# One transfer per half to spread the gates, and VectorE instead of GpSimd for the low parts of the last layer's weights

## The chip, the cores and the metric

The kernel runs on one core of one Trainium2 chip. The metric is the device time of one execution in microseconds (us). Before the change it is 415.8 us, the median of three runs (415.63 to 419.34).

## The reference

Four blocks follow one another on 2 x 512 rows of width 128, each after a layer norm. The last one, in which the change lies, computes all of 160 experts for every row and weighs them by gates of which 8 per row are not zero:

```python
x = x + _L0_xattn_ref(ctx_1024, _layernorm(x), ...)
x = x + _L0_ffn_ref(_layernorm(x), ...)
x = x + _L1_xattn_ref(_layernorm(x), ctx_1024, ctx_1024, ...)
x = x + _L1_ffn_ref(_layernorm(x), ...)

def _L1_ffn_ref(hidden_states, router_w, expert_bias, w_gate, w_down, w_gate_shared, w_down_shared):
    # NUM_EXPERTS, TOP_K, HIDDEN, INTER = 160, 8, 128, 64
    logits = x @ router_w.T + expert_bias[None, :]
    probs = jax.nn.sigmoid(logits)
    top_w, top_idx = jax.lax.top_k(probs, TOP_K)
    top_w = top_w / (jnp.sum(top_w, axis=-1, keepdims=True) + 1e-09) * 2.5
    combine = jnp.zeros((T, NUM_EXPERTS)).at[jnp.arange(T)[:, None], top_idx].set(top_w)
    h1 = jax.nn.silu(jnp.einsum('th,eih->eti', x, w_gate))
    h1w = h1 * combine.T[:, :, None]
    routed = jnp.einsum('eti,ehi->th', h1w, w_down)
    shared = jax.nn.silu(x @ w_gate_shared.T) @ w_down_shared.T
    return routed + shared
```

## The kernel before

Products are made of a high and a low part in fp32r: each product of two matrices is three matmuls of 128x512 (high by high, high by low, low by high; lines 1305 to 1307, function `three`). A low part is the full value minus its high part.

The last layer runs in 20 rounds of 8 experts (`ROUNDS1`). A round has four units (`PER1`): for each half of the rows (512 rows, `half`) two pairs of blocks, where a block of 128 partitions holds two experts of 64. So there are 80 units w. For each unit TensorE makes two "ups" (`up1`, 6 matmuls), ScalarE applies silu to them (`silu1`, line 873), VectorE multiplies by the gates (`weigh1`, line 1261, 128x1024), ScalarE makes the high part of that (`high1`, line 879), VectorE the low part (`low1`, line 1265), and TensorE makes two "downs" (`down1`, 6 matmuls) into an accumulator. TensorE is ahead with the ups by 7 units (`LEAD1`) and by somewhat less later. VectorE goes through the units two at a time: weigh, weigh, low, low. Such a step of two units is called k below, k = w / 2, and a round is two steps.

**The gates.** In the rounds with r % 4 = 0 TensorE spreads the gates over the partitions by small matmuls (line 1666). In the other 15 rounds they come by DMA: the gates of 120 experts are stored once in `gate_dram` (line 505), and for each such round and half, 30 times in all, `spread_gates` (line 495) reads the rows of the 8 experts back, copying each to 64 partitions, into one of three buffers (`turned`, `more_room`, `gate`; the semaphores `l1_spread`). This is 1 MB in two transfers of 64 partitions each: a partition gets four runs of 512 numbers. A buffer is filled again when VectorE has used it.

**The weights.** For each round SyncE loads 512 KB into `raw` (line 481, two buffers). In the first five rounds (r = 0 to 4) GpSimd makes high and low parts of the up and down weights. From r = 5 (`SCALAR_FROM`) ScalarE makes the high parts (`high_ups`, line 888; `high_downs`, line 897) and GpSimd the low parts (`low_weights1`, lines 588 and 591, 128x512 each). The next load into the same `raw` waits until the low part of the down weights is made (`l1_down_split`).

**The order.** The order on each engine is written by hand. On SyncE's queue it is, round by round: the spread of half 0, the load for round r + 4, the spread of half 1. A transfer that waits holds up all behind it on this queue.

Of the kernel before, what the change touches and what calls it, by code (L numbers as in the profile page):

```python
# [4 lines left out]
F32 = mybir.dt.float32  # L5
# [6 lines left out]
P = 128  # L12
# [62 lines left out]
def build_program(nc, x, ctx, conv_w, conv_b, split_in, consts_in, rows_in, bqk_in, w0_in, sel0_in, w1_in, sel1_in, gate_dram,  # L75
# [6 lines left out]
    with stack:  # L82
# [364 lines left out]
        def _(sp):  # L447
# [35 lines left out]
            def spread_gates(r, half):  # L483
                n = spread_index(r, half)
                slot = n % NSPREAD
                if n >= NSPREAD:
                    sp.wait_ge(l1_hw, spread_units(n - NSPREAD))
                elif n == 0:
                    sp.wait_ge(parts1_ready, len(GATE_SETS))
                elif n == 1:  # L490
                    sp.wait_ge(combT1_psum, 1)
                rows_of = gate_dram.rearrange("(k g q i) t -> k q i g t", k=KT - 1, g=ROW_GROUPS, i=2)
                for i in range(2):
                    src = rows_of[r % KT - 1, r // KT, i, :, half * HALF:(half + 1) * HALF]
                    sp.dma_start(spread[slot][i * INTER:(i + 1) * INTER, :].rearrange("p (g t) -> p g t", g=ROW_GROUPS),
                                 src.unsqueeze(0).broadcast_to([INTER, ROW_GROUPS, HALF])).then_inc(l1_spread[slot], 16)

# [6 lines left out]
            sp.wait_ge(gate_rows_ready, 2)  # L504
            sp.dma_start(gate_dram, gate_rows[:, :]).then_inc(gate_rows_stored, 16)
            sp.wait_ge(gate_rows_stored, 16)
            for half in range(2):
# [15 lines left out]
        def _(pool):  # L523
# [48 lines left out]
            def split1(r):  # L572
# [7 lines left out]
                if r >= NDOWN:  # L580
                    pool.wait_ge(l1_down, PER1 * (r - NDOWN + 1))
                split_part(down_hi[r % NDOWN], down_lo[r % NDOWN], raw[r % 2][:, HALF:2 * HALF], HALF, l1_down_split,
                           2 * r)

            def low_weights1(r):

                pool.wait_ge(l1_up_hi, r - SCALAR_FROM + 1)
                pool.tensor_tensor(up_lo[r % NUP], raw[r % 2][:, 0:HALF], up_hi[r % NUP].bitcast(F32), ALU.subtract)\  # L588
                    .then_inc(l1_up_split, 2)
                pool.wait_ge(l1_down_hi, r - SCALAR_FROM + 1)  # L590
                pool.tensor_tensor(down_lo[r % NDOWN], raw[r % 2][:, HALF:2 * HALF], down_hi[r % NDOWN].bitcast(F32),  # L591
                                   ALU.subtract).then_inc(l1_down_split, 2)

# [93 lines left out]
            gate_rests()  # L687
            for r in range(NUP, ROUNDS1):
                (low_weights1 if r >= SCALAR_FROM else split1)(r)

# [237 lines left out]
        def _(dve):  # L928
# [319 lines left out]
            def weigh1(w):  # L1248
                dve.wait_ge(l1_silu, 2 * w + 2)
                r, half, pair = pairs_of(w)  # L1250
                if r % KT == 0:
                    dve.wait_ge(l1_gates, period_gates(w))
                    gates = psum[:, 2 + pair:4 + pair, :]
                else:
                    n = spread_index(r, half)
                    dve.wait_ge(l1_spread[n % NSPREAD], 32 * (n // NSPREAD + 1))
                    gates = by_part(spread[n % NSPREAD][:, pair * HALF:(pair + 2) * HALF])
                if w >= NHW:
                    dve.wait_ge(l1_hi, w + 1 - NHW)
                    dve.wait_ge(l1_lo, w + 1 - NHW)  # L1260
                dve.tensor_tensor(by_part(weighed[w % NHW]), by_part(silus[w % NSILU]), gates, ALU.mult).then_inc(l1_hw, 1)  # L1261

            def low1(w):
                dve.wait_ge(l1_hi, w + 1)
                dve.tensor_tensor(h1_lo[w % NH1], weighed[w % NHW], h1_hi[w % NH1].bitcast(F32), ALU.subtract)\  # L1265
                    .then_inc(l1_lo, 1)

            for w in range(0, UNITS1, 2):
                weigh1(w)
                weigh1(w + 1)  # L1270
                low1(w)
                if w == 0:
                    add_shared()
                low1(w + 1)
                if SUMS_AT <= w < SUMS_AT + NT:
                    sum_gates(w - SUMS_AT)
# [524 lines left out]
```

## Time and profile before

| what | us |
|---|---|
| median of three runs | 415.8 |
| time of the profiled execution | 417.55 |
| span of the profiled execution (first to last instruction) | 415.8 |
| TensorE busy | 387.0 |
| VectorE busy | 350.5 |
| ScalarE busy | 271.2 |
| GpSimd busy | 134.1 |
| start of the first spread of gates | 183.5 |

Busy time is a union: overlapping matmuls of one engine count once. PE is TensorE, PEld its weight loads, DVE is VectorE, ACT is ScalarE, POOL is GpSimd, SPq is SyncE's queue of DMA issues. The DMA share is the mean busy share of the core's 16 DMA engines.

### The profile page before, as it was taken

The page shows a single profiled execution, that of the slowest core. Times are in us where ns is not written, and L with a number is a line of the kernel's source. Part 1 is how long each engine was busy: PE and PEld are TensorE (multiplying, and loading weights), DVE is VectorE, ACT ScalarE, POOL GpSimd, SP SyncE. Part 2 cuts the span into 40 slices and gives each one's busy share as a digit, 9 for nine tenths or more (in the row PEclk, how much of TensorE's full clock was granted, in tenths as well). Part 3 has the DMA queues.
Part 4 walks back from the last instruction along what each step waited for, and adds up shares of the span by engine and source line. Part 5 has one row for each costly group of instructions (what it writes and reads, how often), then busy time and mean ns, then how long its engine had stood idle before and what let it go on. Part 6 is the DMA issues. An engine that isn't in the chain of part 4 may idle for free.

```text
span 415.8 us, 5445 instructions
## 1 busy us (share of the span) xinstructions
PE 387.0 (93%) x1740; PEld 284.8 (68%) x1740; DVE 350.5 (84%) x482; ACT 271.2 (65%) x418; POOL 134.1 (32%) x126
## 2 busy tenths in 40 slices
PE   0799999999799899999998999999999999999996
PEld 0687767676564346577876777778887788778884
DVE  2878878877895647887999999989999899999996
ACT  1652545554356664887866767788877787786772
POOL 3144456632012595341131133324322143320000
PEclk9989999999999999999999999999999999999999
DMA  6401111112012023029996698569896789981821
GB/s 186 155 2 38 38 41 38 38 57 101 1 25 52 2 102 103 0 79 218 220 223 169 150 226 210 129 151 196 195 203 161 167 196 225 210 166 51 188 66 51
DMA packets 26300, 50.20 MB, mean 121 GB/s; under 512 B 2447, under 2 KB 6567, under 8 KB 26271
## 3 DMA queue, kind: packets, MB, share of 16 engines
q1 hardware_dynamic: 24759, 47.99, 49.3%
q10 hardware_dynamic: 1512, 1.86, 1.5%
q8 instruction: 14, 0.23, 0.3%
q14 instruction: 15, 0.12, 0.1%
HBM read 48.04 MB, written 1.02 MB: 118 GB/s over the span
## 4 chain that ended last, share of the span: by engine, by line
PE 51%; DVE 20%; issue 15%; ACT 10%; ACTq 1%; DMA 1%; DVEq 0%; POOL 0%; POOLq 0%
PE psum L1305 14%; PE psum L1307 12%; PE psum L1306 12%; DVE hw L1261 5%; DVE values_room L1261 4%; DVE stacks L1265 3%; ACT par_hi L879 3%; ACT stacks L879 2%; PE psum L1508 2%; PE psum L1475 2%; PE psum L1315 2%; PE psum L1548 1%; DVE xn L951 1%; DVE stacks L1039 1%; DVE stats L939 1%
## 5 line engine op out<-in xcount | busy, mean ns | idle before, releaser
L1305 PE MATMUL psum<-xT_hi,w_hi 128*128 128x512 f32 x224 | 92.8, 414 | 2.0 <-ACT conv_x L873 1.3
L1307 PE MATMUL psum<-xT_hi,w_lo 128*128 128x512 f32 x224 | 89.3, 399 | 0.0
L1306 PE MATMUL psum<-xT_lo,w_hi 128*128 128x512 f32 x224 | 88.8, 396 | 0.0
L1265 DVE TENSOR_TENSOR stacks<-hw,stacks 128x1024 fp32r<-128x1024 f32 x40 | 58.4, 1460 | 5.2 <-ACT stacks L879 4.8
L588 POOL TENSOR_TENSOR w_lo<-raw,w_hi 128x512 fp32r<-128x512 f32 x15 | 25.4, 1697 | 112.0 <-ACT w_hi L888 112.0
L879 ACT ACTIVATE stacks<-hw 128x1024 fp32r<-128x1024 f32 x40 | 42.4, 1059 | 24.1 <-DVE hw L1261 24.1
L1305 PEld LDWEIGHTS psum<-xT_hi,w_hi 128*128 128x128 f32 x224 | 42.4, 189 | 20.6 <-issue 5.9
L1307 PEld LDWEIGHTS psum<-xT_hi,w_lo 128*128 128x128 f32 x224 | 42.4, 189 | 10.0
L1306 PEld LDWEIGHTS psum<-xT_lo,w_hi 128*128 128x128 f32 x224 | 42.7, 190 | 8.3
L1305 PE MATMUL psum<-stacks,h_all 128*128 128x512 f32 x96 | 38.3, 399 | 2.6 <-DVE stacks L1265 2.6
L1307 PE MATMUL psum<-stacks,h_all 128*128 128x512 f32 x96 | 37.8, 393 | 0.0
L1306 PE MATMUL psum<-stacks,h_all 128*128 128x512 f32 x96 | 37.7, 393 | 0.0
L555 POOL TENSOR_TENSOR w_hi<-raw,const 128x512 fp32r<-128x512 f32 (+1 forms) x21 | 22.9, 1091 | 43.7 <-DMA raw<-w_in 11.3
L591 POOL TENSOR_TENSOR h_all<-raw,h_all 128x512 fp32r<-128x512 f32 x12 | 22.9, 1908 | 20.3 <-ACT h_all L897 20.3
L1265 DVE TENSOR_TENSOR par_lo<-values_room,par_hi 128x1024 fp32r<-128x1024 f32 x20 | 24.5, 1225 | 3.9 <-ACT par_hi L879 3.9
L1265 DVE TENSOR_TENSOR stacks<-values_room,stacks 128x1024 fp32r<-128x1024 f32 x20 | 26.5, 1323 | 1.2 <-ACT stacks L879 1.2
L873 ACT ACTIVATE silu_more<-psum 128x512 f32<-128x512 f32 x40 | 23.4, 593 | 5.7 <-PE psum L1307 5.6
L879 ACT ACTIVATE stacks<-values_room 128x1024 fp32r<-128x1024 f32 x20 | 21.2, 1059 | 5.1 <-DVE values_room L1261 5.0
L1305 PEld LDWEIGHTS psum<-stacks,h_all 128*128 128x128 f32 x96 | 18.0, 188 | 9.4 <-issue 5.3
L558 POOL TENSOR_TENSOR w_lo<-raw,w_hi 128x512 fp32r<-128x512 f32 (+1 forms) x21 | 23.5, 1118 | 1.6
L813 ACT ACTIVATE gate<-psum 77x512 f32<-77x512 f32 x32 | 17.0, 591 | 6.9 <-PE psum L1548 6.7
L879 ACT ACTIVATE par_hi<-values_room 128x1024 fp32r<-128x1024 f32 x20 | 21.1, 1054 | 0.1
(269 smaller groups left out, 832.8 us busy)
## 6 DMA issues: line engine op xcount, KB each, us to landing
raw<-w_in SPq DMA_DIRECT2D x20, 512.0 KB, 4.5
turned<-gate_dram SPq DMA_DIRECT2D x20, 512.0 KB, 7.7
more_room<-gate_dram SPq DMA_DIRECT2D x20, 512.0 KB, 9.6
gate<-gate_dram SPq DMA_DIRECT2D x20, 512.0 KB, 11.4
raw<-w_in SPq DMA_DIRECT2D x8, 384.0 KB, 3.1
par<-split_in ACTq DMA_DIRECT2D x1, 528.0 KB, 8.6
resid<-x SPq DMA_DIRECT2D x1, 512.0 KB, 4.0
gate_dram<-gate_rows SPq DMA_DIRECT2D x1, 480.0 KB, 3.3
```

The source lines that it names most:

```text
L555: pool.tensor_tensor(high, full, const[:, ONES:ONES + 1].broadcast_to([P, width]), ALU.mult)\
L558: pool.tensor_tensor(low, full, high.bitcast(F32), ALU.subtract).then_inc(done, 1)
L588: pool.tensor_tensor(up_lo[r % NUP], raw[r % 2][:, 0:HALF], up_hi[r % NUP].bitcast(F32), ALU.subtract)\
L591: pool.tensor_tensor(down_lo[r % NDOWN], raw[r % 2][:, HALF:2 * HALF], down_hi[r % NDOWN].bitcast(F32), ALU.subtract).then_inc(l1_down_spl ...
L813: act.activation(exps[:, i % NE, :], bank[head_bank(i)][0:C, :], ACT.Exp, scale=SCALE).then_inc(exp_done, 1)
L873: act.activation(silus[w % NSILU][:, i * HALF:(i + 1) * HALF], bank[up_place[h][0]], ACT.Silu).then_inc(l1_silu, 1)
L879: act.activation(h1_hi[w % NH1], weighed[w % NHW], ACT.Copy).then_inc(l1_hi, 1)
L1261: dve.tensor_tensor(by_part(weighed[w % NHW]), by_part(silus[w % NSILU]), gates, ALU.mult).then_inc(l1_hw, 1)
L1265: dve.tensor_tensor(h1_lo[w % NH1], weighed[w % NHW], h1_hi[w % NH1].bitcast(F32), ALU.subtract)\
L1305: mm(dst, wh, rh, start=start, stop=False)
L1306: mm(dst, wh, rl, start=False, stop=False)
L1307: return mm(dst, wl, rh, start=False, stop=stop)
```

## The change

1. `gate_dram` has the shape (2, 120, 512) instead of (120, 1024), and is stored by two transfers, one per half. The experts are put in another order on the host (`by_place`), so that the gates of the four blocks of a spread lie behind one another. A spread is then one transfer: its source is two runs of 2048 numbers, each repeated 64 times, its destination is all 128 partitions with 2048 numbers each. VectorE waits for 16 instead of 32 on the semaphore.
2. GpSimd's `low_weights1` is gone. VectorE makes the low parts for r = 5 to 19, in `low_ups` and `low_downs`, after the second low part of a step.

```diff
-                rows_of = gate_dram.rearrange("(k g q i) t -> k q i g t", k=KT - 1, g=ROW_GROUPS, i=2)
-                for i in range(2):
-                    src = rows_of[r % KT - 1, r // KT, i, :, half * HALF:(half + 1) * HALF]
-                    sp.dma_start(spread[slot][i * INTER:(i + 1) * INTER, :].rearrange("p (g t) -> p g t", g=ROW_GROUPS),
-                                 src.unsqueeze(0).broadcast_to([INTER, ROW_GROUPS, HALF])).then_inc(l1_spread[slot], 16)
+                rows_of = gate_dram.rearrange("h (k q i g) t -> h k q i (g t)", k=KT - 1, i=2, g=ROW_GROUPS)
+                src = rows_of[half, r % KT - 1, r // KT, :, :]
+                sp.dma_start(spread[slot][:, :], src.unsqueeze(1).broadcast_to([2, INTER, ROW_GROUPS * HALF])).then_inc(l1_spread[slot], 16)
...
-            sp.dma_start(gate_dram, gate_rows[:, :]).then_inc(gate_rows_stored, 16)
-            sp.wait_ge(gate_rows_stored, 16)
+            for half in range(2):
+                sp.dma_start(gate_dram[half, :, :], gate_rows[:, half * HALF:(half + 1) * HALF]).then_inc(gate_rows_stored, 16)
+            sp.wait_ge(gate_rows_stored, 32)
...
-            def low_weights1(r):
-
-                pool.wait_ge(l1_up_hi, r - SCALAR_FROM + 1)
-                pool.tensor_tensor(up_lo[r % NUP], raw[r % 2][:, 0:HALF], up_hi[r % NUP].bitcast(F32), ALU.subtract)\
-                    .then_inc(l1_up_split, 2)
-                pool.wait_ge(l1_down_hi, r - SCALAR_FROM + 1)
-                pool.tensor_tensor(down_lo[r % NDOWN], raw[r % 2][:, HALF:2 * HALF], down_hi[r % NDOWN].bitcast(F32),
-                                   ALU.subtract).then_inc(l1_down_split, 2)
...
-            for r in range(NUP, ROUNDS1):
-                (low_weights1 if r >= SCALAR_FROM else split1)(r)
+            for r in range(NUP, SCALAR_FROM):
+                split1(r)
...
-                    dve.wait_ge(l1_spread[n % NSPREAD], 32 * (n // NSPREAD + 1))
+                    dve.wait_ge(l1_spread[n % NSPREAD], 16 * (n // NSPREAD + 1))
...
+            def low_ups(k):
+                for h in range(ups_before(k), ups_before(k + 1)):
+                    r, i = divmod(h + 1 - HIGH_UPS_LATER, 2 * PER1)
+                    r += NUP - 1
+                    if i == 0 and SCALAR_FROM <= r < ROUNDS1:
+                        dve.wait_ge(l1_up_hi, r - SCALAR_FROM + 1)
+                        dve.wait_ge(l1_up_split, 2 * r)
+                        dve.tensor_tensor(up_lo[r % NUP], raw[r % 2][:, 0:HALF], up_hi[r % NUP].bitcast(F32), ALU.subtract)\
+                            .then_inc(l1_up_split, 2)
+
+            def low_downs(k):
+                r, i = divmod(2 * k - 2, PER1)
+                r += NDOWN - 1
+                if i == 0 and SCALAR_FROM <= r < ROUNDS1:
+                    dve.wait_ge(l1_down_hi, r - SCALAR_FROM + 1)
+                    dve.wait_ge(l1_down_split, 2 * r)
+                    dve.tensor_tensor(down_lo[r % NDOWN], raw[r % 2][:, HALF:2 * HALF], down_hi[r % NDOWN].bitcast(F32),
+                                      ALU.subtract).then_inc(l1_down_split, 2)
...
                 low1(w + 1)
+                if w > 0:
+                    low_ups(w // 2 - 1)
+                    low_downs(w // 2 - 1)
...
-    gate_dram = nc.dram_tensor("gate_dram", (KE, B * T), F32, kind="Internal").ap()
+    gate_dram = nc.dram_tensor("gate_dram", (2, KE, HALF), F32, kind="Internal").ap()
```

On SyncE's queue, from the store of the gates on, before the change (`turned`, `more_room` and `gate` are the three buffers of the spread, the last numbers are the shape of the destination):

```order
L505 DMA gate_dram<-gate_rows 120x1024
L495 DMA turned<-gate_dram 64x4x512 x2
L495 DMA more_room<-gate_dram 64x4x512 x2
L495 DMA gate<-gate_dram 64x4x512 x2
L481 DMA raw<-w_in 128x1024
L495 DMA turned<-gate_dram 64x4x512 x2
```

The same place after the change:

```order
L504 DMA gate_dram<-gate_rows 120x512 x2
L494 DMA turned<-gate_dram 128x1x2048
L494 DMA more_room<-gate_dram 128x1x2048
L494 DMA gate<-gate_dram 128x1x2048
L481 DMA raw<-w_in 128x1024
L494 DMA turned<-gate_dram 128x1x2048
```

The loads stand where they stood, and each pair of spreads has become one transfer over 128 partitions.

On VectorE, one round in the middle of the layer before the change (lines 1261 are the weighings, 1265 the low parts of the weighed units):

```order
L1261 TENSOR_TENSOR hw<-silu_out,gate 128x1024
L1261 TENSOR_TENSOR values_room<-gated,gate 128x1024
L1265 TENSOR_TENSOR stacks<-hw,stacks 128x1024
L1265 TENSOR_TENSOR stacks<-values_room,stacks 128x1024
L1261 TENSOR_TENSOR hw<-conv_x,turned 128x1024
L1261 TENSOR_TENSOR values_room<-addend,turned 128x1024
L1265 TENSOR_TENSOR stacks<-hw,stacks 128x1024
L1265 TENSOR_TENSOR par_lo<-values_room,par_hi 128x1024
```

The same place after the change:

```order
L1251 TENSOR_TENSOR hw<-silu_out,gate 128x1024
L1251 TENSOR_TENSOR values_room<-gated,gate 128x1024
L1255 TENSOR_TENSOR stacks<-hw,stacks 128x1024
L1255 TENSOR_TENSOR stacks<-values_room,stacks 128x1024
L1265 TENSOR_TENSOR w_lo<-raw,w_hi 128x512
L1274 TENSOR_TENSOR h_all<-raw,h_all 128x512
L1251 TENSOR_TENSOR hw<-conv_x,turned 128x1024
L1251 TENSOR_TENSOR values_room<-addend,turned 128x1024
L1255 TENSOR_TENSOR stacks<-hw,stacks 128x1024
L1255 TENSOR_TENSOR par_lo<-values_room,par_hi 128x1024
```

Two instructions of half the width have come in behind every second step; GpSimd's list ends after round 4.

## Rows read from the trace of the kernel before

**Rows 1.** The page: span, and busy time of each engine with its instructions.

```profile
span 415.8 us, 5445 instructions
PE 387.0 (93%) x1740; PEld 284.8 (68%) x1740; DVE 350.5 (84%) x482; ACT 271.2 (65%) x418; POOL 134.1 (32%) x126
```

**Rows 2.** Stretches: length, busy time of each engine, clock, DMA share, GB/s.

```profile
core 0: us, PE busy (x) PEld busy (x) DVE busy (x) ACT busy (x) POOL busy (x), PEclk, DMA share, GB/s
26.00:30.00 4.00, 4.00 (x15) 3.46 (x16) 3.61 (x7) 1.87 (x2) 3.60 (x3) 0.62 0.02 4
100.00:102.00 2.00, 2.00 (x11) 1.58 (x10) 1.25 (x2) 0.79 (x1) 0.00 (x0) 1.00 0.49 201
200.00:210.00 10.00, 10.00 (x45) 8.10 (x44) 9.80 (x8) 7.78 (x12) 3.85 (x2) 1.00 1.05 220
```

**Rows 3.** The same view of another stretch, with one load of weights only.

```profile
162.00:164.00 2.00, 2.00 (x15) 1.70 (x15) 1.80 (x6) 0.13 (x1) 0.00 (x0) 1.00 0.72 262
```

**Rows 4.** TensorE in order of time: start, duration, at low and at full clock.

```profile
28.80 0.63 PE L1305 MATMUL psum<-xT_hi,w_hi 128*128 128x512 f32 x1
29.23 0.63 PE L1306 MATMUL psum<-xT_lo,w_hi 128*128 128x512 f32 x1
...
303.95 0.39 PE L1305 MATMUL psum<-xT_hi,w_hi 128*128 128x512 f32 x1
304.18 0.39 PE L1306 MATMUL psum<-xT_lo,w_hi 128*128 128x512 f32 x1
```

**Rows 5.** VectorE in order of time over one round.

```profile
296.98 1.22 DVE L1261 TENSOR_TENSOR hw<-silu_out,gate 128x1024 f32<-128x1024 f32 x1
298.12 2.32 DVE L1261 TENSOR_TENSOR values_room<-gated,gate 128x1024 f32<-128x1024 f32 x1
300.36 2.31 DVE L1265 TENSOR_TENSOR stacks<-hw,stacks 128x1024 fp32r<-128x1024 f32 x1
...
303.73 1.21 DVE L1261 TENSOR_TENSOR hw<-conv_x,turned 128x1024 f32<-128x1024 f32 x1
...
308.65 1.22 DVE L1261 TENSOR_TENSOR hw<-xn,more_room 128x1024 f32<-128x1024 f32 x1
```

**Rows 6.** GpSimd in order of time in the same round.

```profile
297.74 1.62 POOL L588 TENSOR_TENSOR w_lo<-raw,w_hi 128x512 fp32r<-128x512 f32 x1 [6.67 <-ACT w_hi L888]
299.31 2.28 POOL L591 TENSOR_TENSOR h_all<-raw,h_all 128x512 fp32r<-128x512 f32 x1
```

**Rows 7.** TensorE's waits from 196 us to the end: total, times, longest.

```profile
PE psum L1305 <- DVE stacks L1265: 3.0, 6, 0.9
PE psum L1305 <- ACT addend L873: 0.5, 1, 0.5
```

**Rows 8.** Groups of VectorE: busy, mean ns; the 512-wide one from 104 to 108 us.

```profile
L1265 DVE TENSOR_TENSOR stacks<-hw,stacks 128x1024 fp32r<-128x1024 f32 x37 | 54.7, 1479 | 1.9 <-ACT stacks L879 1.5
...
L1039 DVE TENSOR_TENSOR stacks<-addend,stacks 128x512 fp32r<-128x512 f32 x2 | 1.3, 688 | 0.1
```

**Rows 9.** The page: DMA issues, KB each, median us to landing.

```profile
raw<-w_in SPq DMA_DIRECT2D x20, 512.0 KB, 4.5
turned<-gate_dram SPq DMA_DIRECT2D x20, 512.0 KB, 7.7
...
gate<-gate_dram SPq DMA_DIRECT2D x20, 512.0 KB, 11.4
```

**Rows 10.** SyncE's queue in order of time: first spreads.

```profile
183.54 1.33 SPq L495 DMA_DIRECT2D turned<-gate_dram  x2
...
189.26 0.66 SPq L481 DMA_DIRECT2D raw<-w_in  x1
```

**Rows 11.** VectorE in order of time at the end: the last step and the last output.

```profile
404.25 1.22 DVE L1261 TENSOR_TENSOR hw<-silu_more,gate 128x1024 f32<-128x1024 f32 x1
...
412.35 1.13 DVE L1282 SCALAR_TENSOR_TENSOR resid<-psum,scale,resid 128x128 f32<-128x128 f32 x4 [0.20 <-PE psum L1715]
```

More of the change, by code:

```diff
@@ L1755, with by_place @@
                            axis=2)
-    gate = arr(L1_ffn_w_gate).reshape(KT, ROW_GROUPS, EC // 2, 2, INTER, P).transpose(2, 0, 5, 1, 3, 4)\
-        .reshape(ROUNDS1, P, ROW_GROUPS * P)
-    down = arr(L1_ffn_w_down).reshape(KT, ROW_GROUPS, EC // 2, 2, P, INTER).transpose(2, 0, 3, 5, 1, 4)\
-        .reshape(ROUNDS1, P, ROW_GROUPS * P)
+    def by_place(w):
+        blocks = w.reshape((KT, BLOCK) + w.shape[1:])
+        first = blocks[0:1].reshape((1, ROW_GROUPS, EC // 2, 2) + w.shape[1:])
+        rest = blocks[1:KT].reshape((KT - 1, EC // 2, 2, ROW_GROUPS) + w.shape[1:]).transpose(0, 3, 1, 2, 4, 5)
+        return np.concatenate([first, rest], axis=0)
+    gate = by_place(arr(L1_ffn_w_gate)).transpose(2, 0, 5, 1, 3, 4).reshape(ROUNDS1, P, ROW_GROUPS * P)
+    down = by_place(arr(L1_ffn_w_down)).transpose(2, 0, 3, 5, 1, 4).reshape(ROUNDS1, P, ROW_GROUPS * P)
     w1_in = np.concatenate([gate, down], axis=2)
```

## The prediction, made before the changed kernel was run

> **What bounds the kernel now.** I read the busy times first. TensorE is busy 387.0 of 415.8 us, VectorE 350.5 [rows 1]. The reader is to see that TensorE has 29 us of idle time in all, some of it before the last layer, so no edit of the last layer can win much. Next the stretches: from 200 to 210 us TensorE is busy 10.00 of 10.00 us and VectorE 9.80 [rows 2]. Matmuls at full clock start 0.23 us apart (303.95, 304.18) [rows 4]; a step k has 24 of them, 5.5 us, a round 11.1. The waits say what TensorE still lacks: from 196 us on it waits 3.0 us in six places for VectorE's low parts and 0.5 us once for ScalarE [rows 7]. That is the most that a relieved VectorE can give.
>
> VectorE is close behind. The first step of the round shown takes it 6.75 us (296.98 to 303.73), the second 4.92 (303.73 to 308.65), together 11.67 [rows 5]. The first holds operations of 2.32 and 2.31 us where the same ones take 1.21 in the second; GpSimd's two low parts run just then, from 297.74 to 301.59 [rows 6]. So GpSimd and VectorE slow each other, here by 1.8 us.
>
> Last the transfers, which are hidden today. In the spread-heavy stretch the DMA share is 1.05 at 220 GB/s, 13.1 GB/s for each of 16 engines; a load of weights alone runs at 201 GB/s with a share of 0.49, 25.6 GB/s per engine [rows 2], or 262 with 0.72, 22.7 [rows 3]. A half spread lands 7.7 to 11.4 us after its issue, a load 4.5 [rows 9]. No VectorE wait is put down to a transfer.
>
> **The change, part by part.**
>
> *Low parts on VectorE.* Added: 30 operations (15 rounds, two each) of 128x512. Such a one takes 0.69 us [rows 8]: 20.6 us. Removed: GpSimd's 30, and with them the slowing of VectorE: up to 1.8 us in each of 15 rounds, 27 us; the low parts of the units alone, 37 at 1479 ns instead of 1.22 us, are 9.6 us of it [rows 8]. The two nearly cancel. VectorE's round becomes 2 x 4.92 + 1.4 = 11.2 us, as long as TensorE's 11.1, and every fourth round TensorE has 8 more matmuls (1.8 us), in which VectorE catches up. So this edit alone is worth the waits that vanish, 0 to 3.5 us; I take 2.7, since sums of gates and new operations fall into the same steps late. What queues behind the new waits on VectorE is the next weighing; the high part it waits for was made a step before, so the wait is empty. SyncE's next load waits for the low part: it goes out about 4 us later, and with it the second spread, which is needed two steps (10 us) later. This is hidden only if a spread lands in under 10 us.
>
> *The store of the gates* in two transfers delays the first spread by one issue, 0.4 us: 183.54 becomes 183.9 [rows 10].
>
> *The spread.* Same bytes: 1,048,576 per half, 30 times. What changes is how the transfer is cut. Today both sides have 64 as their outermost count. Now the destination has 128, but the source is written as 2 rows, each repeated 64 times. [...] The unknown is the number of engines, and no row of before has a transfer whose sides differ. Its bounds are 16 (as the load in rows 2) and 2. I take 2, because it is what the written shape gives if the cutting follows shapes at all; nothing in the program asks for anything else.
>
> [...]
>
> With two engines at 25.6 GB/s a spread takes 1,048,576 / 51,200 = 20.5 us. The three buffers let the next spread be issued before the present one has landed (it needs the buffer of three before), and the load between waits for a step that lies one spread back, so the two engines never run dry. The loads of rounds 6 to 19 put 32 KB each on these two engines too: 14 x 1.28 = 17.9 us. Then the sum, against the profiled execution (span 415.8, which is also the median of the runs, though this execution's own time was 417.55):
>
> first issue 183.9 + 30 x 20.5 = 614.4 + loads 17.9 + 2 from the last byte to the wait's end (a load's 4.5 [rows 9] less its 2.6 us of transfer at 201 GB/s) = 818.2. The last spread is used by the last step, whose first weighing starts at 404.25 now, and the span ends at 415.8 [rows 11]: 11.6 us more, 829.8. TensorE, idle half the time, will probably be at the lower of its two clocks: matmuls then start 0.43 instead of 0.23 us apart (28.80, 29.23), with a granted clock of 0.62 in that stretch [rows 2, 4]. In a spread's 20.5 us 24 such matmuls (10.3 us) are hidden; the 12 or so of the tail cost 0.2 each, 2.4, with the transposes 3. **Sum: 833 us**, twice the present time. The gain of 2.7 is gone, as VectorE and TensorE wait for transfers nearly everywhere after 200 us. Only rounds with r % 4 = 0 run without a spread, and they are short of one transfer's time, so they hide under it.
>
> The bound from below: without the loads, the clock and the 2 us, and with packets a few per cent faster since a run is now 8 KB, 790. From above: 22.7 GB/s [rows 3] makes a spread 23.1 us and the loads 20.2, in all 914.
>
> [...]
>
> **The rivals.**
>
> *All sixteen engines, 413 us.* The transfer is cut along the 128 partitions. Then each engine writes its own partitions at the load's 25.6 GB/s instead of 13.1, a spread takes 2.6 + 2 us, and the later issue does no harm. The gain is the 2.7 us above. For it: the destination's shape, and the load with 128 partitions, which does reach this rate [rows 2]. Against it: the source's two rows. It decides from about 8 engines on: four rounds carry 6 spreads and 4 loads, 8.4 MB, in about 46 us, 182 GB/s, that is 7.1 engines at 25.6; with fewer, transfers set the time.
>
> *Sixteen engines, but VectorE becomes the bound, up to 434.* If the slow operations do not become fast when GpSimd is idle, the 20.6 us come on top: 436, less some of TensorE's 1.8 us of catching up per four rounds. Against it: the slow operations stand exactly beside GpSimd's [rows 5, 6]. It decides where a new operation costs over 1.0 us.
>
> *Two engines at today's spread rate, 1440 us.* If 13.1 GB/s is not due to two engines meeting at one destination but to the repeated source, a spread takes 40 us: 183.9 + 1200 + 35 + 2 + 14.6. Against it: the rate of the half spreads goes with a share of 1.05 for all 16 [rows 2], and two engines have far less company.
>
> **How the numbers follow.** Two engines at about the load's rate 0.81, two engines much slower 0.03, sixteen with the gain 0.12, sixteen with VectorE as the bound 0.04. The prediction is the first, 833. Its own bounds, 790 to 915, hold about 8 in 10 already, so the range stops there; the remaining 2 in 10 lie mainly near 413. One per cent (4.2 us) is about what a measurement of this kernel can tell from no change. Faster by over 1% needs more than every wait in rows 7: 0.02. Within 1%: 0.12. Slower: 0.86.
>
> **What would show it.** In the profile after: a mean DMA share of about 0.12 at some 50 GB/s from 200 us on; 20 us or more between the landings of spreads, and the issues on SyncE's queue 20 us apart; VectorE waiting for transfers into `turned`, `more_room` and `gate`, 9 to 15 us each time in 30 steps; low clock on TensorE. The step on VectorE is right if no operation of lines 1251 and 1255 takes 2.3 us after round 4 and those of lines 1265 and 1274 take 0.69. The prediction is wrong if the share is near 0.8 and a spread lands within 5 us.

## The result, and the profile after

The changed kernel takes 828.7 us (median of 4 runs, 827.80 to 831.12) against 416.9 us for the kernel before on the same chip; the ratio is 1.987, with a 95% interval of 1.976 to 1.999. The prediction was 833 us, in a range of 790 to 915. Its reason holds (the DMA share is 0.13 at 53 GB/s where only spreads run, that of two DMA engines in sixteen), but three of its numbers were off and partly cancelled, and what it said of the other cases was tested too, with one clear miss. Executions of one kernel differ (413.59 to 421.99 us with the low parts alone, 485.51 to 502.39 with four copies); in the experiments the ratios leave out those more than 1.5% above the fastest of their kernel, the medians keep them, and the profiled executions of two versions (the low parts alone, and four copies) are such ones, read for where they wait and at which rate, not for how long they take.

The page of the kernel after: span, busy times, then in 40 slices TensorE's busy tenths, its granted clock, the DMA share and GB/s. They answer to [rows 1].

```profile
span 829.3 us, 5417 instructions
PE 445.9 (54%) x1740; PEld 322.2 (39%) x1740; DVE 349.4 (42%) x512; ACT 269.0 (32%) x418; POOL 80.5 (10%) x96
PE   3999989997333328433326643334834333933323
PEclk9999999999666667766657957666956666966665
DMA  5011201301212122211112121211221211111111
GB/s 171 20 39 39 79 9 30 104 26 54 72 53 72 54 72 73 73 53 56 69 73 73 52 73 53 73 74 53 73 72 53 72 53 54 53 53 53 53 53 39
```

No engine is busy for more than 54% of the span, and once the spreads have started the DMA engines look idle too: a share of one or two tenths. That is the trap of this profile. Two engines that never rest are 2/16 = 0.125 of sixteen. The low share beside a GB/s that stays at 53 wherever no load of weights is under way shows a full pipe, not an empty one. From the eleventh slice on (about 207 us) TensorE is idle most of the time, and its granted clock lies at six or seven tenths in most slices. The first spread starts at 183.5 us, and the clock is still full from 184 to 200 us (1.00), where TensorE is busy 16.00 of 16 us.

Stretches of the kernel after, columns as in [rows 2], where the spread-heavy stretch had a share of 1.05 at 220 GB/s:

```profile
184.00:200.00 16.00, 16.00 (x74) 11.98 (x74) 8.34 (x9) 10.28 (x17) 0.00 (x0) 1.00 0.12 48
300.00:400.00 100.00, 42.59 (x145) 32.41 (x145) 34.63 (x33) 26.11 (x40) 0.00 (x0) 0.70 0.18 65
700.00:800.00 100.00, 48.07 (x175) 36.00 (x174) 36.99 (x49) 28.07 (x43) 0.00 (x0) 0.74 0.13 53
```

From 700 to 800 us there are spreads only. VectorE in order of time, the first weighing of each half that comes by DMA (the last brackets: how long VectorE had been idle, and what ended it):

```profile
206.22 1.23 DVE L1251 TENSOR_TENSOR hw<-xn,turned 128x1024 f32<-128x1024 f32 x1 [12.62 <-DMA turned<-gate_dram]
...
397.61 1.23 DVE L1251 TENSOR_TENSOR hw<-conv_x,turned 128x1024 f32<-128x1024 f32 x1 [15.97 <-issue]
...
417.42 1.22 DVE L1251 TENSOR_TENSOR hw<-xn,more_room 128x1024 f32<-128x1024 f32 x1 [14.81 <-DMA more_room<-gate_dram]
...
439.59 1.23 DVE L1251 TENSOR_TENSOR hw<-silu_more,gate 128x1024 f32<-128x1024 f32 x1 [15.96 <-issue]
...
795.14 1.23 DVE L1251 TENSOR_TENSOR hw<-xn,more_room 128x1024 f32<-128x1024 f32 x1 [14.81 <-DMA more_room<-gate_dram]
...
815.05 1.23 DVE L1251 TENSOR_TENSOR hw<-silu_more,gate 128x1024 f32<-128x1024 f32 x1 [14.91 <-DMA gate<-gate_dram]
...
825.94 1.13 DVE L1294 SCALAR_TENSOR_TENSOR resid<-psum,scale,resid 128x128 f32<-128x128 f32 x4 [0.21 <-PE psum L1727]
```

These starts are the clock of the kernel. Two of them with only a spread between lie 19.8 or 19.9 us apart (397.61 to 417.42, 795.14 to 815.05): 1,048,576 bytes in 19.9 us are 52.7 GB/s, 26.3 for each of two engines. Two with a load of weights between as well lie 22.2 us apart (417.42 to 439.59). Compare [rows 5], where weighings of one half and the next lay 5 to 7 us apart. For 14 of the 30 waits the trace names no releaser but "issue", and the page has no landing times for these spreads; the spacing is the same where it names the transfer.

The rest of VectorE's list, and SyncE's queue:

```profile
449.87 1.23 DVE L1255 TENSOR_TENSOR stacks<-values_room,stacks 128x1024 fp32r<-128x1024 f32 x1 [0.21 <-ACT stacks L869]
451.01 0.69 DVE L1265 TENSOR_TENSOR w_lo<-raw,w_hi 128x512 fp32r<-128x512 f32 x1
451.61 0.68 DVE L1274 TENSOR_TENSOR h_all<-raw,h_all 128x512 fp32r<-128x512 f32 x1
```

```profile
183.46 0.61 SPq L494 DMA_DIRECT2D turned<-gate_dram  x1
184.11 0.52 SPq L494 DMA_DIRECT2D more_room<-gate_dram  x1
184.68 17.12 SPq L494 DMA_DIRECT2D gate<-gate_dram  x1
201.84 19.53 SPq L481 DMA_DIRECT2D raw<-w_in  x1
```

The third spread takes 17.1 us to issue and the load behind it 19.5 us, while earlier spreads are under way: the first of them is weighed at 206.22 us. The 44 issues from here on take 288 us in all, 21 of them over 5 us each; for another 315 us the queue waits for VectorE's semaphores.

### The profile page after: what moved, and what is told of

Same layout as the page of the kernel before. It is cut to its first block, busy times and chain, and to the rows that moved or that the text cites. A ratio compares the mean times of both kernels' runs of the same rounds, so it can differ in the third digit from the quotient of the medians.

```text
span 829.3 us, 5417 instructions
## 1 busy us (share of the span) xinstructions
PE 445.9 (54%) x1740; PEld 322.2 (39%) x1740; DVE 349.4 (42%) x512; ACT 269.0 (32%) x418; POOL 80.5 (10%) x96
## 4 chain that ended last, share of the span: by engine, by line
DMA 32%; PE 20%; issue 16%; SPq 12%; another core or an unknown queue 8%; DVE 8%; ACT 3%; ACTq 1%; POOL 0%; DVEq 0%; POOLq 0%
DMA gate<-gate_dram 15%; DMA turned<-gate_dram 11%; SPq L481 10%; DMA more_room<-gate_dram 5%; PE psum L1317 5%; PE psum L1319 4%; PE psum L1318 4%; SPq L494 2%; DVE hw L1251 2%; PE psum L1520 1%; PE psum L1487 1%; PE psum L1327 1%; DVE h_all L1274 1%; PE psum L1560 1%
## 5 line engine op out<-in xcount | busy, mean ns | idle before, releaser
L1317 PE MATMUL psum<-stacks,h_all 128*128 128x512 f32 x96 | 50.5, 526 | 225.7 <-DVE stacks L1255 225.7
L1317 PE MATMUL psum<-xT_hi,w_hi 128*128 128x512 f32 x224 | 101.9, 455 | 62.1 <-ACT gated L863 45.3
L1318 PE MATMUL psum<-xT_lo,w_hi 128*128 128x512 f32 x224 | 96.7, 432 | 0.0
L1319 PE MATMUL psum<-xT_hi,w_lo 128*128 128x512 f32 x224 | 96.4, 430 | 0.0
L1317 PE MATMUL psum<-stacks,par_hi 128*128 128x512 f32 x24 | 13.1, 546 | 70.7 <-DVE stacks L1255 70.7
L1255 DVE TENSOR_TENSOR stacks<-hw,stacks 128x1024 fp32r<-128x1024 f32 x40 | 49.0, 1226 | 3.7 <-ACT stacks L869 3.6
L1318 PE MATMUL psum<-stacks,h_all 128*128 128x512 f32 x96 | 46.8, 487 | 0.0
L1319 PE MATMUL psum<-stacks,h_all 128*128 128x512 f32 x96 | 46.1, 480 | 0.0
L1251 DVE TENSOR_TENSOR hw<-silu_more,gate 128x1024 f32<-128x1024 f32 x5 | 6.1, 1225 | 78.2 <-issue 63.3
L1251 DVE TENSOR_TENSOR hw<-silu_more,more_room 128x1024 f32<-128x1024 f32 x5 | 6.1, 1226 | 77.5 <-issue 77.5
L1251 DVE TENSOR_TENSOR hw<-conv_x,turned 128x1024 f32<-128x1024 f32 x5 | 6.1, 1225 | 76.5 <-issue 62.0
L1251 DVE TENSOR_TENSOR hw<-silu_out,gate 128x1024 f32<-128x1024 f32 x5 | 6.1, 1225 | 74.6 <-DMA gate<-gate_dram 59.5
L554 POOL TENSOR_TENSOR w_hi<-raw,const 128x512 fp32r<-128x512 f32 (+1 forms) x21 | 22.9, 1092 | 43.7 <-DMA raw<-w_in 11.4
```

Of the source, the lines that this page charges most:

```text
L554: pool.tensor_tensor(high, full, const[:, ONES:ONES + 1].broadcast_to([P, width]), ALU.mult)\
L1317: mm(dst, wh, rh, start=start, stop=False)
L1318: mm(dst, wh, rl, start=False, stop=False)
L1319: return mm(dst, wl, rh, start=False, stop=stop)
```

## The experiments

The versions are named e1 to e12, at their results. Each was run beside the kernel before on the same chip, and its ratio is against that one's time (416.05, 416.45 and 416.43 us in three sittings). The span is also told from the first spread's issue on, because what lies ahead of it differs by up to 3.5 us between executions (in the kernel before: 415.8 - 183.5 = 232.3 us). The reference for the stretches is the kernel before:

```profile
200.00:225.00 25.00, 23.95 (x103) 18.87 (x102) 24.39 (x18) 16.91 (x25) 6.58 (x4) 1.00 1.00 223
275.00:370.00 95.00, 94.92 (x414) 74.20 (x413) 89.78 (x67) 76.03 (x117) 32.30 (x18) 1.00 0.88 190
```

### Which part of the change costs the time

The changed kernel with `low_weights1` put back on GpSimd, so that only the spread and the store of the gates differ from before:

```diff
-            for r in range(NUP, SCALAR_FROM):
-                split1(r)
+            for r in range(NUP, ROUNDS1):
+                (low_weights1 if r >= SCALAR_FROM else split1)(r)
```

> The spread as after the change (source of two rows outermost), the low parts left on GpSimd. Theory: the spread alone doubles the time, 829 us within 1%, DMA share near 0.13 where only spreads run, 30 spreads of 19.9 us. Rival (both parts are needed): well under 829 us.

Measured (e4): 830.2 us. The spread alone doubles the time, and who makes the low parts makes no difference under it. Its stretch from 300 to 400 us has the DMA share and the GB/s of the changed kernel:

```profile
300.00:400.00 100.00, 44.48 (x148) 34.01 (x149) 33.48 (x28) 28.84 (x44) 6.35 (x5) 0.70 0.18 65
```

### The source's outermost count

One transfer into all 128 partitions again, but with the source written so that the repetition is outermost. The two experts of a block then lie in alternate partitions, and the weights and the selecting matrix are laid out for that on the host:

```diff
-                sp.dma_start(spread[slot][:, :], src.unsqueeze(1).broadcast_to([2, INTER, ROW_GROUPS * HALF])).then_inc(l1_spread[slot], 16)
+                sp.dma_start(spread[slot][:, :], src.unsqueeze(0).broadcast_to([INTER, 2, ROW_GROUPS * HALF])).then_inc(l1_spread[slot], 16)
...
-    sel1_in[row, q, 0:INTER] = one
-    sel1_in[row + 1, q, INTER:P] = one
+    sel1_in[row, q, 0::2] = one
+    sel1_in[row + 1, q, 1::2] = one
```

> The spread is still one transfer into 128 partitions from two source rows of 8 KB, each read 64 times, but the source is written with 64 as its outermost count and the two rows inside; partitions take the two experts of a block in turn, and the weights and selectors are ordered to match. VectorE makes the low parts, as after the change. Theory (the engines are chosen by the outermost counts, 2 and 128 gave two engines): now 64 and 128 allow 16, a spread takes under 5 us, time 413 us (411 to 416), DMA share up to 0.6 in the last layer. Rival (two source rows read over and over are slow to read, however the transfer is written): time stays near 829 us. Rival (VectorE's new operations and the late loads set the time): between 420 and 436 us.

Measured (e1): 413.2 us, ratio 0.994 (0.991 to 0.996), 229.5 us from the first spread on (410.9 - 181.4). Two stretches, TensorE's waits from 184 to 410 us, and the landings of the spreads:

```profile
184.00:200.00 16.00, 16.00 (x67) 12.23 (x68) 12.33 (x12) 11.81 (x19) 0.00 (x0) 1.00 0.69 272
...
275.00:370.00 95.00, 95.00 (x420) 74.88 (x419) 89.08 (x88) 75.44 (x116) 0.00 (x0) 1.00 0.51 194
```

```profile
PE psum L1317 <- DVE stacks L1255: 1.2, 2, 1.0
```

```profile
turned<-gate_dram SPq DMA_DIRECT2D x10, 1024.0 KB, 6.0
more_room<-gate_dram SPq DMA_DIRECT2D x10, 1024.0 KB, 6.3
gate<-gate_dram SPq DMA_DIRECT2D x10, 1024.0 KB, 7.9
```

The bytes, the repetition and the destination are those of the changed kernel. Only the order of the source's two dimensions is another, and 272 GB/s at a share of 0.69 is 24.6 GB/s on each of 16 engines. So the doubling comes from the outermost count of 2. The spreads land somewhat later than the 5 us that were expected, which costs nothing here. This version is faster than both kernels.

The same spread with GpSimd's low parts:

> As the kernel with the 64 outermost in the source, but the low parts of the weights stay on GpSimd: one transfer on all engines alone, without the move to VectorE. Theory: the transfers were hidden before, so a faster spread is worth nothing, 415.8 us (414.5 to 417). If the move to VectorE is what gains, this one lies 1 to 3 us above the one with VectorE. Rival (the faster spreads themselves relieve VectorE or the clock): equally fast as with VectorE, 413 us.

Measured (e2): 416.5 us, ratio 1.001 (0.998 to 1.004). TensorE's wait is that of [rows 7], to the tenth:

```profile
PE psum L1304 <- DVE stacks L1264: 3.0, 6, 0.9
```

Its span from the first spread on is 232.4 us, that of the kernel before 232.3. Spreads that land in 6.1, 6.4 and 7.3 us (the medians of the three buffers) instead of 7.7, 9.6 and 11.4 are worth nothing by themselves. With this spread, all of the gain belongs to the low parts.

### The low parts alone

The kernel before with the second part of the change (the low parts on VectorE) and nothing else; of its edit only the calls are shown:

```diff
                 low1(w + 1)
+                if w > 0:
+                    low_ups(w // 2 - 1)
+                    low_downs(w // 2 - 1)
```

> The kernel before, with its two transfers of 64 partitions per spread, and only the low parts moved to VectorE. Theory: the doubling of the time is all in the spread, so this runs at 413 us (411 to 420). The second spread of a round is issued about 4 us later than before and its transfers take 8 to 11 us; if that is too late, VectorE waits for transfers 1 to 3 us in each of 12 rounds and the time is 420 to 440 us. Rival (the move to VectorE brings a wait that costs a large part of the 413 us): over 450 us.

Measured (e3): 417.1 us, ratio 1.001 (0.998 to 1.004), so no gain. One stretch, and VectorE at the start of the second half of a round:

```profile
275.00:370.00 95.00, 92.83 (x405) 72.63 (x404) 85.31 (x80) 72.54 (x112) 0.00 (x0) 0.99 0.88 185
```

```profile
263.55 1.23 DVE L1252 TENSOR_TENSOR hw<-xn,more_room 128x1024 f32<-128x1024 f32 x1 [0.87 <-DMA more_room<-gate_dram]
```

VectorE now comes to spreads that have not landed: 0.9 us here, 3.6 us in seven such places (five of them put down to "issue"), where the kernel before has one of 0.4. The explanation to be tested: the issue of the second spread stands behind the load, the load waits for the low part of the down weights, and that is now made later. For the test the load goes behind both spreads of a round:

```diff
                 for half in range(2):
                     if r % KT > 0:
                         spread_gates(r, half)
-                    if half == 0 and r + NUP < ROUNDS1:
-                        load_weights(r + NUP)
+                if r + NUP < ROUNDS1:
+                    load_weights(r + NUP)
```

> The kernel with two transfers of 64 partitions per spread and VectorE making the low parts, with one change: on SyncE's queue the load of weights stands behind both spreads of its round instead of between them. Theory (that version gained nothing because the load waits for VectorE's low part and holds up the second spread, whose transfer is slow): VectorE's waits for the spreads go and it runs at 413 us (412 to 415). Rival (the slow spreads themselves, at a DMA share of 1.05, take as long as they are needed in any order): 417 us, no change.

Measured (e7): 417.4 us, ratio 1.004 (1.001 to 1.006). The expectation was missed, though VectorE waits for no spread any more:

```profile
200.00:225.00 25.00, 21.74 (x93) 16.89 (x92) 20.68 (x20) 16.49 (x25) 0.00 (x0) 1.00 0.74 159
275.00:370.00 95.00, 95.00 (x418) 75.26 (x418) 88.82 (x84) 76.64 (x117) 0.00 (x0) 1.00 0.94 199
```

```profile
208.00 0.63 ACT L879 ACTIVATE w_hi<-raw 128x512 fp32r<-128x512 f32 x1 [3.93 <-DMA raw<-w_in]
```

TensorE is busy 95.00 of 95 us in the middle of the layer, but lost 3.3 us at its start, where the kernel before loses 1.1. The load of round 6, which the kernel before issues at 189.3 us [rows 10], went out at 195.7 and ScalarE waited 3.9 us for it. One wait was traded for another. So the next version moves the loads from that of round 7 on, and leaves that of round 6 in its place:

```diff
-                    if half == 0 and r + NUP < ROUNDS1:
+                    if half == (1 if r > 2 else 0) and r + NUP < ROUNDS1:
```

> The kernel before with the low parts on VectorE, the load moved behind both spreads from the load of round 7 on, that of round 6 left where it was (issued at about 190 us). Theory (the gain of the low parts on VectorE, 2.7 us, was lost first to late second spreads, then, with all loads moved, to the late load of round 6): neither wait is there, TensorE is busy 95.0 of 95 us from 275 to 370 us and 24.5 or more of 25 from 200 to 225 us, 412.5 to 414.5 us, ratio about 0.993. Rival (the two transfers per spread cost something else): 416 to 417.5 us.

Measured (e12): 413.1 us, ratio 0.993 (0.990 to 0.995), 229.4 us from the first spread on (411.2 - 181.85), as long as in the interleaved kernel.

```profile
200.00:225.00 25.00, 24.99 (x110) 19.24 (x109) 23.99 (x23) 19.15 (x29) 0.00 (x0) 1.00 0.85 189
...
275.00:370.00 95.00, 95.00 (x420) 74.88 (x419) 89.09 (x89) 75.39 (x115) 0.00 (x0) 1.00 0.86 190
```

The spread in one transfer is not needed for the gain. A line of order does as much. With the fast spread the order no longer counts:

> The interleaved kernel (one transfer of all 128 partitions, source cut 64 times outermost, low parts on VectorE, 413.2 us) with the load of weights behind both spreads of a round on SyncE's queue. Theory (with spreads that land in 6 to 8 us the order of load and second spread no longer matters in the middle; only the load of round 6 goes out 11 us later, at about 194.4 instead of 183.4 us): ScalarE waits for it up to 3 us at about 200 us, otherwise nothing changes; 413 to 415 us. Rival (the early load is part of the gain): above 416 us. Rival (the second spread is still late in the interleaved kernel): under 412 us.

Measured (e11): 412.5 us, ratio 0.992 (0.989 to 0.995), 229.5 us from the first spread on (413.0 - 183.46). TensorE is busy 25.00 of 25 us from 200 to 225 us, without a wait for the load of round 6, where up to 3 us had been allowed for. The loads land in 3.7 us (median) beside these spreads, and in 5.8 beside the slower ones of e7.

### Where the rate of the half spreads comes from

The changed layout with one run of 8 KB for each partition, but two transfers of 64 partitions:

```diff
-                sp.dma_start(spread[slot][:, :], src.unsqueeze(1).broadcast_to([2, INTER, ROW_GROUPS * HALF])).then_inc(l1_spread[slot], 16)
+                for i in range(2):
+                    sp.dma_start(spread[slot][i * INTER:(i + 1) * INTER, :],
+                                 src[i, :].unsqueeze(0).broadcast_to([INTER, ROW_GROUPS * HALF])).then_inc(l1_spread[slot], 16)
...
-                    dve.wait_ge(l1_spread[n % NSPREAD], 16 * (n // NSPREAD + 1))
+                    dve.wait_ge(l1_spread[n % NSPREAD], 32 * (n // NSPREAD + 1))
```

> Two transfers of 64 partitions per spread as before, but with the changed layout, so that a partition gets one run of 8 KB instead of four of 2 KB; VectorE makes the low parts, the load stands between the spreads. Theory (64 partitions at a time on all 16 engines are slow because two engines meet at one destination): landing stays near 10 us for each transfer and the time at 417 us. Rival (the short runs were slow): landing near 5 us, time 413 us.

Measured (e8): 416.8 us, ratio 1.002 (0.999 to 1.006).

```profile
275.00:370.00 95.00, 95.00 (x420) 74.88 (x419) 88.85 (x87) 75.55 (x116) 0.00 (x0) 1.00 0.85 195
```

195 GB/s at a share of 0.85 is 14.3 GB/s per engine with runs of 8 KB; the kernel before has 190 at 0.88, 13.5, with runs of 2 KB. The interleaved kernel has 23.8 in the same stretch. So it is not the length of the runs that halves the rate. What is left of the difference is the 64 partitions, and that the interleaved kernel reads two rows in turn; no run tells these two apart, and no trace shows whether two engines meet at one destination. Nor are 64 partitions the only cut at about half the rate: a transfer into all 128 runs at 14.0 GB/s per engine further down. This version has the loads where e3 has them. Its profiled execution, one of its fastest at 415.1 us, shows TensorE busy throughout and takes 230.1 us from the first spread on (413.3 - 183.25), so most of the gain is there. In this order a spread comes just in time or just too late, it seems, and that may differ between executions; why the median has no gain is not shown.

### Between 2 and 16 engines

The prediction said that 8 engines would be enough. To cut the source into more rows, the gates are stored several times (`COPIES`), and the one transfer reads a copy for each group of partitions:

```diff
-                rows_of = gate_dram.rearrange("h (k q i g) t -> h k q i (g t)", k=KT - 1, i=2, g=ROW_GROUPS)
+                rows_of = gate_dram.rearrange("h (k q i) c g t -> h k q (i c) (g t)", k=KT - 1, i=2)
                 src = rows_of[half, r % KT - 1, r // KT, :, :]
-                sp.dma_start(spread[slot][:, :], src.unsqueeze(1).broadcast_to([2, INTER, ROW_GROUPS * HALF])).then_inc(l1_spread[slot], 16)
+                sp.dma_start(spread[slot][:, :], src.unsqueeze(1).broadcast_to([2 * COPIES, INTER // COPIES, ROW_GROUPS * HALF]))\
+                    .then_inc(l1_spread[slot], 16)
...
```

Two copies, an outermost count of 4:

> As after the change, but every run of gates is stored twice, and a spread reads four source rows, each 32 times: outermost counts 4 and 128. VectorE makes the low parts. Theory (as many engines as the largest number up to 16 that divides both outermost counts): four engines, a spread takes half of 19.9 us, 9.95, so 30 of them 298 us; with the 34 us of loads and gaps and the start at 184 plus about 2 us for two more stores, and 14 us of tail, 525 to 540 us. Rival (the number of engines does not follow the source's count): 829 us, or 413.

Measured (e5): 568.4 us, above the 525 to 540 that were expected. Two weighings with only a spread between, and two stretches, the first with spreads only:

```profile
469.85 1.22 DVE L1255 TENSOR_TENSOR hw<-conv_x,turned 128x1024 f32<-128x1024 f32 x1 [6.17 <-issue]
479.81 1.23 DVE L1255 TENSOR_TENSOR hw<-xn,more_room 128x1024 f32<-128x1024 f32 x1 [4.96 <-DMA more_room<-gate_dram]
```

```profile
215.00:225.00 10.00, 6.60 (x22) 4.92 (x21) 4.80 (x4) 2.98 (x4) 0.00 (x0) 0.83 0.25 104
340.00:350.00 10.00, 10.00 (x41) 6.91 (x40) 7.56 (x8) 5.91 (x10) 0.00 (x0) 0.81 0.16 60
```

A spread by itself takes the 10 us of the expectation: a share of 0.25, four engines of 16, and 26.3 GB/s each. What the expectation lacked is idle time of the engines: about the rounds whose gates TensorE spreads, the share falls below 0.25, as in the second stretch. Four copies, a count of 8:

> As before it with four stored copies: outermost counts 8 and 128. Theory: eight engines, 5 us for a spread. Four rounds carry 6 spreads and 4 loads, about 30 + 5 us of transfer on the busiest engines in about 46 us, so the transfers are hidden again but for the start, where three spreads and the eight stores of about 1 to 2 us each come first: 415 to 425 us. Rival (an overhead per round keeps the transfers on the path): 440 us or more.

Measured (e6): 498.5 us (four executions, 485.5 to 502.4), far from the 415 to 425 that were expected even at its fastest. Four copies with each spread in four transfers of 32 partitions (some partitions then hold the gates of the pair's other expert; bytes and work are the same):

```diff
-                sp.dma_start(spread[slot][:, :], src.unsqueeze(1).broadcast_to([2 * COPIES, INTER // COPIES, ROW_GROUPS * HALF]))\
-                    .then_inc(l1_spread[slot], 16)
+                for s in range(4):
+                    sp.dma_start(spread[slot][s * 32:(s + 1) * 32, :], src.unsqueeze(1).broadcast_to([8, 4, ROW_GROUPS * HALF]))\
+                        .then_inc(l1_spread[slot], 16)
```

> The kernel with four stored copies and outermost counts of 8, but each spread written as four transfers of 32 partitions, whose source is the same 8 rows, each repeated 4 times (the gates of some partitions are then those of the pair's other expert, so the output is not the reference's). Still 8 engines and the same bytes, 8 KB per partition. [...] Theory (the partitions written at the same time slow one another; the number of engines alone does not): each engine returns to about 25 GB/s in place of 16.1, the DMA share from 300 to 400 us falls from 0.52 to about 0.36 at 140 GB/s or more, and the time is 415 to 428 us. Rival (8 engines as such are slow): share 0.5 or more at about 134 GB/s, 490 to 500 us.

Measured (e9): 420.1 us, ratio 1.009 (1.006 to 1.011). Eight copies, a count of 16, in one transfer:

> Eight stored copies, one transfer per spread with outermost counts of 16 and 128: 16 engines with 8 partitions each, so that the number of engines is full again, from 16 source rows in place of 2. Theory (the outermost count sets the number of engines, and 16 are enough at any rate down to 16 GB/s each): no wait of VectorE for a transfer after 210 us; 16 stores ahead delay the first spread from 183.5 to about 196 us, so TensorE idles some 5 to 8 us there, and the time is 418 to 425 us. [...] Rival (repeated rows or more stored rows are what is slow, not the number of engines): the time stays near 500 us.

Measured (e10): 424.5 us, ratio 1.019 (1.015 to 1.023). The stretch from 300 to 400 us of each, in this order: two copies, four, four in quarters, eight.

```profile
300.00:400.00 100.00, 68.63 (x246) 51.84 (x245) 53.87 (x50) 45.19 (x70) 0.00 (x0) 0.82 0.32 110
```

```profile
300.00:400.00 100.00, 86.70 (x350) 65.72 (x349) 73.21 (x69) 62.67 (x98) 0.00 (x0) 0.93 0.52 134
```

```profile
300.00:400.00 100.00, 100.00 (x439) 79.14 (x438) 94.37 (x104) 77.59 (x118) 0.00 (x0) 1.00 0.48 178
```

```profile
300.00:400.00 100.00, 100.00 (x440) 79.32 (x439) 94.40 (x104) 78.19 (x119) 0.00 (x0) 1.00 0.78 182
```

These stretches mix spreads and loads of weights. Shorter ones in which only spreads are under way, in this order: four copies, four in quarters, eight, and the interleaved kernel (e11):

```profile
213.00:220.00 7.00, 5.12 (x15) 4.06 (x16) 3.06 (x3) 2.49 (x4) 0.00 (x0) 0.76 0.50 112
```

```profile
209.00:214.00 5.00, 3.62 (x16) 2.68 (x15) 3.34 (x3) 4.83 (x8) 0.00 (x0) 1.00 0.51 210
```

```profile
214.00:219.00 5.00, 5.00 (x23) 4.04 (x22) 4.21 (x5) 4.29 (x8) 0.00 (x0) 1.00 1.03 226
```

```profile
185.00:190.00 5.00, 5.00 (x22) 2.83 (x22) 4.94 (x6) 3.67 (x8) 0.00 (x0) 1.00 0.98 397
```

The share is that of 8, 8, 16 and 16 engines. GB/s over 16 times the share is the rate of a busy engine: 14.0, 25.7, 13.7 and 25.3; two copies have 26.0 and the changed kernel 25.5 (53 at 0.13 from 700 to 800 us). So there are two rates, about 26 and about half of it. Two versions have the same 8 source rows, bytes and outermost count of 8, and differ in the cut: one transfer into 128 partitions (14.0, TensorE busy 86.7) or four into 32 each (25.7, TensorE busy 100.0). So eight engines as such are not slow. That partitions written at the same time slow one another is the author's theory: no trace shows which engine writes which partitions at what time, and the number of transfers differs as well. What is left above 413 us in the last two versions lies mostly at the start: the additional stores move the first spread from 183.5 to 188.1 and 195.4 us, and VectorE waits 5.0 and 11.2 us for it.

```profile
202.76 1.23 DVE L1255 TENSOR_TENSOR hw<-xn,turned 128x1024 f32<-128x1024 f32 x1 [11.21 <-DMA turned<-gate_dram]
```

In these runs neither the number of engines nor the 128 partitions alone decides which of the two rates a transfer has. Two copies run at 26.0 and four at 14.0, both in one transfer; eight copies run at 13.7 where the interleaved kernel, with 16 engines as well, runs at 25.3 from two source rows. What sets the rate stays open.

## Why the prediction was right, and where it was not

- **Two engines, from the outermost count of 2: right.** The spread alone makes the doubling (e4, 830.2 us). In one transfer into 128 partitions, where only spreads run, the share is 0.13 with a source count of 2 (the changed kernel), 0.25 with 4 (e5), 0.50 with 8 (e6), 1.03 with 16 (e10) and 0.98 with 64 (e11, 397 GB/s): that of 2, 4, 8, 16 and 16 engines. The prediction chose 2 from the written shape, with no row of before that shows it. That the number of engines is the largest up to 16 that divides both counts is the theory put forward for e5: it fits at these counts, and no others were run. The interleaved kernel's one transfer over 128 partitions has a higher rate than two of 64 (23.8 against 13.5 GB/s per engine from 275 to 370 us), the one with eight copies has not (13.7), and the interleaved one brought no time by itself (e2, ratio 1.001).
- **A spread in 20.5 us: it took 19.9.** The 25.6 GB/s of a load of weights was a little low, as each of the two engines gave 26.3; over 30 spreads this is 18 us less. The bound of 790 also counted packets a few per cent faster for runs of 8 KB, for which no row of before has a figure; e8 has 14.3 GB/s per engine with such runs, the kernel before 13.5 with runs of 2 KB, loads included. "The two engines never run dry" held: the starts keep the same spacing to the end.
- **Loads at 1.28 us each: mis-sized.** The 14 loads cost 2.2 us each (22.2 - 19.9 and the like), 31 us, not 17.9. Equal bytes per engine at the same rate was too cheap an estimate for a load among these spreads. Why a load costs nearly twice its bytes was not tried.
- **The ends.** The first spread went out at 183.46, not 0.4 us later: the two stores take 0.80 us of the queue in place of 0.36, but each carries half of the bytes and lands in 2.6 us in place of 3.3, and the spread waits for that. From first issue to first weighing 22.8 us passed (206.22 - 183.46), 19.9 and 2.9. So 183.5 + 597 + 31 + 2.9 = 814.4, where the last weighings begin at 815.05. The tail of 14.3 us (829.3 - 815.05) was forecast at 11.6 + 3 = 14.6, with the clock at the lower level as predicted (0.62 from 815 to 829 us); from 300 to 400 us its mean was 0.70, between the two clocks of [rows 2]. The sum of 833 was near because the spreads' 18 us too much and the loads' 13 us too little nearly cancel.
- **What would show it.** Share 0.13 at 53 GB/s (predicted 0.12 at 50), VectorE waiting 12 to 17 us for most halves by DMA (predicted 9 to 15; in rounds that follow one with gates by TensorE only 1 to 6), no operation of 2.3 us, low parts of 0.69 and 0.68 us: as predicted. The issues on SyncE's queue were to start 20 us apart, and do so only where no load stands between them, at the end. The step on the queue also knew only waits for semaphores; they are 315 us, and the issues themselves hold it for 288 us more. Neither left the two engines without work.
- **"The low parts on VectorE are worth 2.7": right in size, wrong in its condition.** From the first spread on, 232.3 us became 229.5, 229.5 and 229.4 in e1, e11 and e12: 2.8 or 2.9 us. But "this edit alone" brought nothing (e3). The step said that the late second spread is hidden only if a spread lands in under 10 us; the rows had 11.4 for one of the buffers [rows 9], and the step did not draw the conclusion.
- **VectorE as the bound: rightly given little chance.** VectorE was busy 346.3 us in e1, 4 less than before, with 30 operations more.
- **"It decides from about 8 engines on": wrong.** The step put 8 engines at 25.6 GB/s each against a need of 182 GB/s. In one transfer they gave 134 GB/s, 16.1 each, and 498.5 us. The need was about right: from 300 to 400 us the versions in which TensorE is never short move 158 to 182 GB/s, from 275 to 370 us 183 to 199. The rate per engine was wrong, as it is no constant: 14.0 in one transfer, 25.7 in quarters, and with the quarters eight engines are indeed enough (e9).

## What to carry to other kernels

Before two transfers are merged into one, look at the outermost count of both sides: here a repeated source written as "2 rows, each 64 times" left two engines to do the work, and the profile showed it as a low share that hardly changed (0.13 at 53 GB/s from 700 to 800 us), while "64 times two rows" used all sixteen (0.98 at 397 GB/s in e11). When work moves to another engine, look at what waits for that work: here 2.8 us were lost to a load standing in front of a spread, and came back by the order on one queue. A transfer's time is a rate times the number of engines only after a run has shown that rate for that cut.

## What the runs showed of the hardware that was not expected

- From the first spread of the changed kernel on, the shortest issues on SyncE's queue take 0.33 us, but 17.1 and 19.5 us are taken where two or more spreads of two engines are still under way, and over 5 us by 21 of the 44. The loads of weights are among them (the 19.5 us), though a load keeps all 16 engines busy in the kernel before (a share of 0.96 and 0.98 in the half microseconds from 162.5 to 163.5 us); their median landing went from 4.5 [rows 9] to 17.0 us.
- In stretches with spreads only, transfers of 8 KB runs from separate source rows ran at 25.5, 26.0, 14.0 and 13.7 GB/s per busy engine with 2, 4, 8 and 16 engines in one transfer, but at 25.7 with 8 engines in quarters and 25.3 with 16 engines and two rows in turn.
- Two weighings with a spread and a load of weights between lie about 22.1 us apart, two with a spread alone 19.9: 2.2 us more, where a sixteenth of the load's 512 KB at the spread's 26.3 GB/s per engine would take 1.25 us.
